# Attention scores from two float32r pieces per operand, two heads side by side in TensorE's rows

## What was changed

q and k are split into two float32 pieces, the first rounded to float32r, and the three products high-high, rest-high, high-rest lie as 3 x 16 = 48 rows. Two heads lie side by side, at partitions 0 and 64, and are multiplied in two 64-row strips of the array, each into a bank of its own. The late masks that VectorE added to the 128-wide score units, and the split of the maxima on GpSimd, go: all score masks are added by TensorE, also in strips, and the maxima are transposed as float32 and split by VectorE. The four-head 128-wide maxima become one instruction per head. The feed-forward tile is four parts in place of two. `arrange()` has new rules; it now fills pairs of banks, counts a change between dense, strip and column work, and may pull work forward from later groups.

```diff
-NTERM = 6
-NPIECE = 3
+NTERM = 3
+NPIECE = 2
+STRIP = 64
 KROWS = NTERM * HD
 SROWS = KROWS + NPIECE
-Q_PIECE = (0, 1, 2, 0, 1, 0)
-K_PIECE = (0, 0, 0, 1, 1, 2)
+Q_PIECE = (0, 1, 0)
+K_PIECE = (0, 0, 1)
...
-        q_st = sb("q_st", [P, STACKS, GH, T], BF16)
-        k_st = sb("k_st", [P, STACKS, GH, T], BF16)
+        q_st = sb("q_st", [P, STACKS, PAIR, T], F32R)
+        k_st = sb("k_st", [P, STACKS, PAIR, T], F32R)
...
-            def max_unit(n, k, h):
+            def max_unit(n, k, p):
 
                 at = n % STACKS
...
                 i, c, w = MAXU[k]
-                bank = free_bank("max", n, k * GH + h)
-                bank = bank[:, 0:SHARED_MAX[k] * w].rearrange("p (h w) -> p h w", w=w)
-                for d in range(SHARED_MAX[k]):
-                    last = nc.tensor.matmul(bank[:, d], q_st[0:KROWS, at, h + d, i * P:(i + 1) * P],
-                                            k_st[0:KROWS, at, h + d, c * HALF:c * HALF + w], start=(d == 0),
-                                            stop=(d == SHARED_MAX[k] - 1))
-                last.then_inc(m_fill, 1)
+                each = GH // MAX_PARTS[k] // PAIR
+                pair = [free_bank("max", n, k, p, s) for s in range(PAIR)]
+                for d in range(each):
+                    for s in range(PAIR):
+                        rows = slice(s * STRIP, s * STRIP + KROWS)
+                        last = nc.tensor.matmul(pair[s][:, d * w:(d + 1) * w], q_st[rows, at, p * each + d, i * P:(i + 1) * P],
+                                                k_st[rows, at, p * each + d, c * HALF:c * HALF + w], start=(d == 0),
+                                                stop=(d == each - 1), tile_position=(s * STRIP, 0))
+                last.then_inc(m_fill, PAIR)
...
-            def score(n, k, h):
+            def score(n, k, p):
...
-                bank = free_bank("score", n, k, h)
-                bank = bank[:, 0:shared(k) * w].rearrange("p (h w) -> p h w", w=w)
-                mask = diagonal(c, j) and not masked_late(n, k)
-                for i in range(shared(k)):
-                    last = nc.tensor.matmul(bank[:, i], k_st[0:SROWS, at, h + i, j * P:(j + 1) * P],
-                                            q_st[0:SROWS, at, h + i, q0:q0 + w], start=(i == 0),
-                                            stop=i == shared(k) - 1 and not mask)
+                each = GH // score_parts(k) // PAIR
+                pair = [free_bank("score", n, k, p, s) for s in range(PAIR)]
+                mask = diagonal(c, j)
+                for d in range(each):
+                    for s in range(PAIR):
+                        rows = slice(s * STRIP, s * STRIP + SROWS)
+                        last = nc.tensor.matmul(pair[s][:, d * w:(d + 1) * w], k_st[rows, at, p * each + d, j * P:(j + 1) * P],
+                                                q_st[rows, at, p * each + d, q0:q0 + w], start=(d == 0),
+                                                stop=not mask and d == each - 1, tile_position=(s * STRIP, 0))
                 if mask:
-                    last = nc.tensor.matmul(bank[:, :, 0:P], tri_k, identb[:, None, :].broadcast_to([P, shared(k), P]),
-                                            start=False, stop=True)
-                last.then_inc(m_fill if masked_late(n, k) else s_fill, 1)
+                    squares = [bank[:, 0:each * w].rearrange("p (d w) -> p d w", w=w)[:, :, 0:P] for bank in pair]
+                    for step in range(2):
+                        for s in range(PAIR):
+                            rows = slice(s * STRIP, (s + 1) * STRIP)
+                            eye = eye_halves[rows, step, None, :].broadcast_to([STRIP, each, P])
+                            last = nc.tensor.matmul(squares[s], tri_halves[rows, step, :], eye, start=False,
+                                                    stop=(step == 1), tile_position=(s * STRIP, 0))
+                last.then_inc(s_fill, PAIR)
...
-                nc.tensor.matmul(bank[:, 0:P], max_pc[:, half, :], identb[:], start=True, stop=True).then_inc(m_fill, 1)
+                nc.tensor.transpose(bank[:, 0:P], row_max[:, n % 2, half, :], ident[:]).then_inc(m_fill, 1)
...
-                nc.vector.tensor_copy(max_pcT[:, half, :], bank[0:NPIECE * GH * 4, 0:P]).then_inc(m_out, 1)
+                turned_max = bank[0:GH * 4, 0:P]
+                high, low = (max_pcT[:, half, k, :] for k in range(NPIECE))
+                link(nc.vector.tensor_scalar(high.bitcast(F32R), turned_max, -1.0, None, ALU.mult))
+                nc.vector.scalar_tensor_tensor(low, turned_max, -1.0, high, ALU.mult, ALU.subtract).then_inc(m_out, 1)
```

More of the change, by code:

```diff
@@ L8 @@
 F32 = mybir.dt.float32
+F32R = mybir.dt.float32r
 BF16 = mybir.dt.bfloat16
@@ L54, with parts @@
 HALF_OF = [i // 4 for i, c, w in MAXU]
-SHARED_MAX = [GH if w == P else 1 for i, c, w in MAXU]
+PAIR = 2
+FPARTS = 4
+def parts(w):
+    return 1 if w <= QTR else 2
+MAX_PARTS = [parts(w) for i, c, w in MAXU]
 BANKS, P_COLS, STACKS = 7, 2304, 3
-MOST = 4
+MOST_HELD, DENSE_MOST = {"max": 5, "score": 4}, 5
 RUNS = ((0, 1, 2, 3), (4, 5, 6, 7), (8, 9, 10, 11))
 AHEAD = NU * GH + 8
-SPARE = 4000
-STACK_INC = 16 * 2
+SWITCH = 230
+SPARE = 6000
+STACK_INC = 16 * 4
+ROWS_INC = 16 * 2
 Y_INC = 16 * 2
-PIECES_INC = 16 * 2 * NTERM
+HIGHS_INC = 16 * 2 * 2
+FIRST_INC = 16 * NTERM
 def chain(b, r):
@@ L88, in ffn @@
 def ffn(b, *tiles):
-    return [("ffn", b, t, part) for t in tiles for part in range(2)]
+    return [("ffn", b, t, part) for t in tiles for part in range(FPARTS)]
 def proj(b, *halves):
@@ L187, in width, with score_parts, slots @@
     return (c + 1) * HALF - max(c * HALF, j * P)
[L190 to L197, removed]
+def score_parts(k):
+    return parts(width(k))
+def slots(n_parts):
+    return PAIR if n_parts == 1 else 1
 def regions():
@@ L245, in arrange @@
     ready = {"scalar": 0, "vector": 0}
-    maxima = [("max", n, j) for n in range(GROUPS) for j in range(NU * GH) if j % SHARED_MAX[j // GH] == 0]
-    scored, maxed, heads, summed, exps, begun = 0, 0, 0, 0, {}, False
+    maxima = [("max", n, k, p) for n in range(GROUPS) for k in range(NU) for p in range(MAX_PARTS[k])]
+    scores = [("score", n, k, p) for n in range(GROUPS) for k in range(NU) for p in range(score_parts(k))]
+    scored, maxed, heads, summed, exps = 0, 0, 0, 0, {}
     placed, chores = {}, []
-    to_turn = [(n, half) for n in range(GROUPS) for half in range(2)]
+    to_turn, to_place = [(n, half) for n in range(GROUPS) for half in range(2)], {}
     gates = {}
-    wide, values_free = True, 0
-    pool, pool_todo, pool_free, split, gated = [], [], 0, {}, {}
+    mode, values_free = "dense", 0
+    pool, pool_todo, pool_free, pooled, founds = [], [], 0, {}, {}
     def pool_work(ready, *works):
@@ L266, in pump, with held, free_pairs, turn_to @@
             pool_free = max(pool_free, todo[0]) + POOL[todo[1][0]]
[L267 to L270, removed]
+            pooled[todo[1]] = pool_free + GATED
     def engine_of(kind):
         return "scalar" if kind in ON_S or kind == "score" else "vector"
+    def held(engine):
+        return sum(reader[i] == engine and free[i] > clock for i in range(BANKS))
+    def free_pairs():
+        return sum(at <= clock for at in free) // PAIR
     def may_fill(kind):
[L276 to L280, removed]
+        if kind in ("max", "score"):
+            return free_pairs() and held(engine_of(kind)) + PAIR <= MOST_HELD[kind]
+        return min(free) <= clock and held(engine_of(kind)) < DENSE_MOST
+    def turn_to(new):
+        nonlocal clock, mode
+        clock += SWITCH if mode != new else 0
+        mode = new
+    def fill(what, columns, kind="dense"):
         nonlocal clock
+        turn_to(kind)
         at = min(range(BANKS), key=lambda i: free[i])
@@ L287, in fill, with fill_pair @@
         return at
+    def fill_pair(what, columns):
+        first = fill(what + (0,), 0, "strips")
+        free[first] = float("inf")
+        return [first, fill(what + (1,), columns, "strips")]
     def read(what, at, columns):
@@ L294, in do_max, with do_score @@
     def do_max():
-        nonlocal maxed, heads, wide
+        nonlocal maxed, heads
         what = maxima[maxed]
-        k = what[2] // GH
+        n, k = what[1:3]
         i, c, w = MAXU[k]
         order.append(what)
-        wide = w > P
         maxed += 1
[L302 to L313, removed]
-        order.append(what)
[L315 to L323, removed]
+        each = GH // MAX_PARTS[k]
+        heads += each
+        for at in fill_pair(what, w * each // PAIR):
+            read(what, at, 5 * w // 2 + 190 if i > 3 and c == 0 else each // PAIR * (5 * w // 2 + 310))
+        if k in (3, NU - 1):
+            to_place[n, k // 4 and 1] = ready["vector"] + GATED
+    def do_score():
+        nonlocal scored
+        what = scores.pop(0)
+        n, k = what[1:3]
+        order.append(what)
+        each = GH // score_parts(k)
+        scored += each
```

(182 more changed lines are left out.)

236 lines of the change are left out of this document (83 added, 153 removed).

## What the kernel has to compute

```python
xn = _layernorm(x, axis=-1)                      # x: (4, 1024, 256) float32
q = split_heads(xn @ Wq.T + bq)                  # 16 heads of 16
k = split_heads(xn @ Wk.T + bk)
v = split_heads(xn @ Wv.T + bv)
q, k = rope(q), rope(k)
att = jnp.einsum('bhqd,bhkd->bhqk', q, k) / 4.0
att = jnp.where(jnp.tril(ones), att, -jnp.inf)   # causal
y = jnp.einsum('bhqk,bhkd->bhqd', softmax(att), v)
attn = merge_heads(y) @ Wo.T + bo
h = relu(where(mask_of_top4_of_16_blocks, xn @ w1.T + b1, 0))   # 1024 hidden
out = x + attn + h @ w2.T + b2
```

## The kernel as it stood

| what | value |
|---|---|
| median of three runs | 803.04 us |
| profiled execution, span | 801.0 us |
| TensorE busy (PE) | 784.9 us, 98% |
| weight loads of TensorE (PEld, overlap PE) | 472.6 us, 59% |
| VectorE busy (DVE) | 603.6 us, 75% |
| ScalarE busy (ACT) | 409.4 us, 51% |
| GpSimd busy (POOL) | 336.4 us, 42% |
| share of PE in the chain that ended last | 89% |

### Profiler output for the unedited kernel

How to read it: one execution, slowest core, us unless ns; L and a number is a source line. 1 busy time by engine, 2 the same in 40 slices (tenths; PEclk the granted TensorE clock), 3 DMA queues, 4 the chain that set the end, 5 groups by cost and what they waited for, 6 DMA issues and landing times.

```text
span 801.0 us, 14032 instructions
## 1 busy us (share of the span) xinstructions
PE 784.9 (98%) x4987; PEld 472.6 (59%) x4987; DVE 603.6 (75%) x1641; ACT 409.4 (51%) x862; POOL 336.4 (42%) x347
## 2 busy tenths in 40 slices
PE   8999989999999999999999999999999999999998
PEld 3677545544545566555756655665666646565675
DVE  6868968888998778587796878669586778869413
ACT  4523444756465455446373654646365445646462
POOL 4495056766241169458234227818702013112120
PEclk9999999999999999999999999999999999999999
DMA  8962523433243636242161634424060464210021
GB/s 263 283 179 80 158 69 89 177 76 112 79 148 97 160 112 179 81 134 81 29 194 37 151 99 123 169 70 141 5 201 25 102 153 108 66 42 15 3 79 54
DMA packets 66357, 88.59 MB, mean 111 GB/s; under 512 B 7360, under 2 KB 34880, under 8 KB 66288
## 3 DMA queue, kind: packets, MB, share of 16 engines
q1 hardware_dynamic: 66288, 87.70, 37.5%
HBM read 49.71 MB, written 37.98 MB: 109 GB/s over the span
## 4 chain that ended last, share of the span: by engine, by line
PE 89%; DVE 5%; issue 2%; POOL 1%; ACT 1%; DMA 1%; SPq 0%; DVEq 0%; ACTq 0%; POOLq 0%
PE o_bank L1271 16%; PE banks L1190 14%; PE banks L1253 14%; PE banks L1176 14%; PE banks L1160 13%; PE banks L1134 7%; PE banks L1143 3%; PE banks L1219 3%; PE banks L1257 2%; POOL x_sb L923 1%; DVE part_max L1479 1%; DVE banks L1482 1%; ACT probs L1057 1%; PE banks L1124 1%; DVE row_max L1471 1%
## 5 line engine op out<-in xcount | busy, mean ns | idle before, releaser
L1057 ACT ACTIVATE probs<-banks 128x512 f32<-128x512 f32 (+1 forms) x608 | 309.0, 585 | 289.1 <-PE banks L1257 136.2
L1253 PE MATMUL banks<-q_st,k_st 99*128 99x512 bf16 (+3 forms) x768 | 208.8, 327 | 2.9 <-DVE row_max L1482 0.7
L1190 PE MATMUL banks<-k_st,q_st 96*128 96x512 bf16 (+3 forms) x768 | 208.6, 327 | 1.1 <-DVE row_max L1474 0.4
L1479 DVE TENSOR_REDUCE part_max<-banks 128x1 f32<-128x512 f32 x256 | 159.4, 677 | 6.8 <-PE banks L1190 6.2
L1482 DVE CUSTOM_DVE_ANT_0 banks<-banks,tri,part_max 128x512 f32<-128x512 f32 (+2 forms) x192 | 108.7, 622 | 51.4 <-PE banks L1190 50.9
L1271 PE MATMUL o_bank<-probs,v_sb 128*17 128x512 f32 (+3 forms) x1536 | 133.2, 487 | 0.0
L1160 PE MATMUL banks<-xnT,w_sb 128*128 128x256 f32 x512 | 131.5, 383 | 0.5 <-DVE row_max L1471 0.5
L1482 DVE CUSTOM_DVE_ANT_0 banks<-banks,tri 128x512 f32<-128x512 f32 (+2 forms) x192 | 102.0, 578 | 28.9 <-PE banks L1190 28.8
L1176 PE MATMUL banks<-w_sb,hT 128*128 128x256 f32 x512 | 121.7, 382 | 0.0
L1253 PEld LDWEIGHTS banks<-q_st,k_st 99*128 99x128 bf16 x768 | 70.5, 97 | 73.1 <-ACT probs L1057 16.6
L1190 PEld LDWEIGHTS banks<-k_st,q_st 96*128 96x128 bf16 x768 | 69.0, 98 | 68.8 <-issue 19.5
(11 more groups left out here) (106 smaller groups left out, 788.4 us busy)
## 6 DMA issues: line engine op xcount, KB each, us to landing
term_scratch<-pieces SPq DMA_DIRECT2D x84, 256.0 KB, 3.1
q_st<-term_scratch SPq DMA_DIRECT2D x16, 768.0 KB, 6.0
k_st<-term_scratch SPq DMA_DIRECT2D x16, 768.0 KB, 8.4
y_scratch<-o_norm SPq DMA_DIRECT2D x31, 256.0 KB, 2.4
gates<-gate_scratch SPq DMA_DIRECT2D x24, 256.0 KB, 6.3
acc<-in_x SPq DMA_DIRECT2D x8, 512.0 KB, 3.9
rope_sb<-y_scratch SPq DMA_DIRECT2D x15, 256.0 KB
out<-acc SPq DMA_DIRECT2D x7, 512.0 KB, 2.9
```

Of the source, the lines that this page charges most:

```text
L1057: nc.scalar.activation(probs[:, h:h + shared(k), PROBS_AT[u]:PROBS_AT[u] + w], bank, ACT.Exp, scale=SCALE).then_inc(s_out, 1)
L1190: last = nc.tensor.matmul(bank[:, d], q_st[0:KROWS, at, h + d, i * P:(i + 1) * P], k_st[0:KROWS, at, h + d, c * HALF:c * HALF + w], start= ...
L1253: last = nc.tensor.matmul(bank[:, i], k_st[0:SROWS, at, h + i, j * P:(j + 1) * P], q_st[0:SROWS, at, h + i, q0:q0 + w], start=(i == 0), st ...
L1479: ins = nc.vector.tensor_reduce(part_max[:, h, at:at + 1], bank[:, 0:w], AX.X, ALU.max)
```

## On the chip

Change in run time: +4.2%.

The changed kernel took 837.52 us (median of 4 runs, 835.25 to 839.16) where the kernel before took 802.85 us (801.26 to 803.17): a ratio of 1.042, 95% interval 1.040 to 1.045. TensorE still sets the end; its matmuls cover fewer columns, and yet take longer.

A forecast was written before the change was run, and what follows sets the result against it. TensorE was taken to bound the kernel: 803 us, minus 113 for halved max and score, plus 31 for masks, transposes and changes, plus 15 for waits, about 736; some 10 back for freer order gave 726 us, range 684 to 780.

The forecast's parts named there:

- TensorE bounds the kernel: Steady stretch, 300 to 500 us: TensorE busy 199.1 of 200 us, so columns taken off it shorten the time until VectorE is full.
- VectorE would not fill up: VectorE loses 22.5 us of masks, gains small maxima and splits, and stays near 595 us, 83% of the new time.
- a float32r strip takes one column per cycle and two strips run at once: Max and score matmuls: assumed rate and overlap of float32r 64-row strips, which no row of the kernel showed.
- The way to the other side: Float32r columns cost two cycles or strips don't overlap; nothing halves, only additions remain, near 840 us; slower overall had chance 0.14.
- the 227 us of max and score: Max and score lines, 14.4% and 14.0% of the chain, would halve in paired strips: minus 113 us.
- The step that failed most: On TensorE, changes between dense, strip and column work and weight loads no longer hidden by short pairs: 20 us added.
- Masks plus 6 us: Score masks that VectorE added, 8 units in 32, come to TensorE as strip steps: about 6 us added.
- The float32 transposes of the maxima: Transposing the maxima as float32 would add 5 us to TensorE.
- Waits, some 15 us: Pairs of banks among seven make TensorE wait for VectorE more often: some 15 us added in all.
- a freer order gives back 10 us: A freer order of work that pulls work forward should give back some 10 us of the 736 us sum.

## Afterwards

### Why it came out slower

The main cause: the pairs of strips (two heads side by side, each in 64 of TensorE's 128 rows) did halve the matmuls' columns, but each change between 64-row strips and the whole array brought weight loads out from under the matmuls that used to cover them, and dense work follows strips 231 times. By the records the first weight load of dense work began 163 ns ahead of its matmul before and 2 ns ahead in the changed kernel, the first one after dense work 214 and 2 ns (medians). In the changed kernel each dense run takes 0.197 us more than it did, 1.92 us in place of 1.73 for eight records: an estimated 45 us at most for 231 runs. Put alone into the kernel before, one 64-row strip for its bf16 scores with columns, order and banks unchanged, it took the time from 804.0 to 856.35 us, 38 us of it in the dense steps. Float32r adds to it: with q and k read as bf16 and all else of the change kept, the kernel took 796.93 us in place of 837.52.

The Trainium skill says it on the page "TensorEngine Tiling (Array Packing)", section "Key Properties": "Changing tiling mode (not just tile) drains the TensorE". The trace agrees: pairs that follow pairs step in 231 ns, the last before dense work in 329.

Point by point:

- That TensorE bounds the kernel and VectorE would not fill up: right. VectorE is busy 580.2 us, 69%; the forecast had 595 us, which is 82% of its 726 us and not the 83% it gives.
- That a float32r strip takes one column per cycle and two strips run at once: right for 512-wide pairs within a run of strips, 231 ns for two heads of 512 columns where one took 0.22 us. The way to the other side that the prediction named, two cycles per column or no overlap, with 840 us, came near the time, but neither happened there.
- That the 227 us of max and score (the two lines that multiply q by k) would therefore halve, minus 113 us: wrong. From start to start, max and score steps gave 39 us (15.3 and 23.6). With q and k read as bf16, in the same strips and order, max took 101.4 and score 89.0 us, 79 us less than before the change; so about 40 of the missing 74 us went with float32r's type, and the rest are the ends of runs, 0.1 us for each last pair, waits, and some 5 us of lower clock.
- The step that failed most: 20 us for "changes between dense, strip and column work and weight loads that a short pair no longer hides", a price that no row gave. Dense steps alone rose by 50.5 us, some 40 of them by the changes and 10 by the clock, and float32r's part, 40.6 us by the kernel with bf16 operands, comes on top, on the side of the strips. That kernel's clock was also higher, 0.983 against 0.975, some 7 us of it.
- Masks plus 6 us: too small. Mask steps rose by 20.4 us, with 768 short matmuls in place of 320. The float32 transposes of the maxima, 5 us in the forecast, took 3.3 us more by their steps (6.7 against 3.4).
- Waits, some 15 us: about right. By the records TensorE's idle time rose by 19.6 us, most of it scores waiting for ScalarE. The records hide some waiting: the 138 pairs of 512 in the middle of a run took 23 us more in all, at the full clock, than 231 ns each.
- The clock was not in the sum at all. At 0.975 it took (1 - 0.975) x 835.6 = 21 us, before 2 us. It falls into the steps above and is no further term.
- That a freer order gives back 10 us: not seen. A dense run follows strips 231 times, 238 before, and TensorE's idle time rose; no run had the old order in its place.

What stays open: the surcharge was not taken out of the changed kernel cleanly, since with its dense matmuls in half the rows, too, the clock was 0.878 and the time 859.85 us; how much of the 20 us of masks is the strips' own was not tried; nor was the changed kernel run without its waits.

### What to carry to other kernels

Packing two small contractions into row strips pays by the run: count how often the work goes from strips to the whole array and back, and charge each dense run the 0.2 us that it took here and each run of strips 0.1 us at its end, and with a four-byte type another 0.1 us at its start. Where runs hold about three pairs, as here, that takes back most of the halving. Fewer bytes in the stationary operand gave back 40.6 us here; longer runs, which the figures also ask for, were not tried. In a model that deals the order, check the price of a change against a trace: this kernel's `arrange()` charges 230 cycles, 96 ns at 2.4 GHz, for each change, so 192 ns there and back, where the three add up to 0.4 us.

### What the runs showed of the hardware

- A dense run's surcharge after 64-row strips hardly depended on its length (four records 1.061 us in place of 0.864, eight 1.924 in place of 1.73) nor on the strips' type (1.92 us after float32r and after bf16).
- With nearly all work in half of the array's rows the granted clock was lower. With all large matmuls of the kernel before in one 64-row strip, TensorE was busy 99% and the granted clock was still 0.932; from 12.5 to 56.8 us it was 0.50 with TensorE busy for 43.6 of 44.3 us, where the kernel before had 1.00 with 42.9. With the changed kernel's dense work in a strip it was 0.878; with only the scores of the kernel before in a strip, 0.998. Whether the unused rows did it, or the values, which differ in these runs too, was not isolated. In the changed kernel itself it fell to the lower level at about 480 us, in a stretch in which 512-wide pairs followed each other every 0.6 us in place of 0.23. From the timeline of the changed kernel there (start, us, engine, line, operation):

```profile
477.34 0.49 PE L1269 MATMUL banks<-q_st,k_st 50*128 50x512 f32 x2
477.94 0.50 PE L1201 MATMUL banks<-k_st,q_st 48*128 48x512 f32 x2
478.58 0.50 PE L1269 MATMUL banks<-q_st,k_st 50*128 50x512 f32 x2
```

- A busy TensorE is no proof that it streams: these records last 0.5 us each, so that the engine counts as nearly always busy, and only their distance tells that it waited.
